# Mask constants in another expert item, and another order of scores and projection in masked steps

**Profiler page.** One profiled execution on the slowest core, in us unless ns is written; L12 is line 12 of the kernel. 1 busy time (PEld: TensorE's weight loads), 2 busy tenths in 40 slices (PEclk: granted clock), 3 DMA queues, 4 the chain that ended last, 5 costly groups with the idle time before them and its releaser, 6 DMA issues.

```text
span 448.9 us, 15250 instructions; the slowest of 8 cores (446.2 to 448.9 us)
## 1 busy us (share of the span) xinstructions
PE 390.5 (87%) x5940; PEld 318.1 (71%) x5940; DVE 270.9 (60%) x966; ACT 209.1 (47%) x525; POOL 83.6 (19%) x164
## 2 busy tenths in 40 slices
PE   7889999777789999879999999688899857888997
PEld 6667777666566677669999999565677746556686
DVE  6578888456788878572432522777564355676732
ACT  6235554524445554435556566333534332435354
POOL 5222221212122221110000210202211122122110
PEclk9689999899899999889999999999888996999999
DMA  4533346003634346000000110112210031112100
GB/s 100 119 104 88 95 120 184 14 0 85 164 76 105 89 103 191 1 2 1 2 1 7 31 37 8 37 31 56 55 38 1 1 73 36 37 44 66 38 2 25
DMA packets 61634, 25.49 MB, mean 57 GB/s; under 512 B 50555, under 2 KB 57212, under 8 KB 61564
## 3 DMA queue, kind: packets, MB, share of 16 engines
q1 hardware_dynamic: 60732, 24.26, 22.1%
q10 hardware_dynamic: 832, 0.26, 0.3%
HBM read 10.08 MB, written 0.26 MB: 23 GB/s over the span
## 4 chain that ended last, share of the span: by engine, by line
issue 78%; POOL 15%; PE 3%; DMA 1%; DVE 1%; ACT 1%; ACTq 0%; POOLq 0%; SPq 0%; DVEq 0%
POOL RSTD L468 5%; POOL PARTS L479 5%; POOL XB L474 4%; DMA W<-weights 1%; PE OB L1323 1%; POOL GATE L512 1%; PE T L1310 0%; PE A L1175 0%; ACTq L320 0%; PE MB L1124 0%; PE MB L1300 0%; PE S L1223 0%; DVE XN L560 0%; PE A L1180 0%; ACT PT L1039 0%
## 5 line engine op out<-in xcount | busy, mean ns | idle before, releaser
L609 DVE TENSOR_REDUCE NEGM<-S 128x4 f32<-128x308 f32 (+1 forms) x144 | 79.8, 572 | 10.6 <-PE S L1233 6.1
L468 POOL TENSOR_TENSOR RSTD<-VE,NHALF 128x1 f32<-128x1 f32 x55 | 30.1, 548 | 183.0 <-DVE VE L554 183.0
L984 ACT ACTIVATE PTC<-T 77x512 f32<-77x512 f32 x72 | 40.6, 591 | 48.6 <-PE T L1253 47.6
L616 DVE RECIPROCAL REC<-OB 128x128 f32<-128x128 f32 x36 | 34.4, 956 | 44.0 <-PE OB L1290 44.0
L984 ACT ACTIVATE PT<-T 128x512 f32<-128x512 f32 x72 | 40.1, 594 | 42.6 <-PE T L1268 26.3
L479 POOL TENSOR_TENSOR PARTS<-QK,PARTS 128x256 bf16<-128x256 f32 x36 | 24.1, 669 | 167.4 <-ACT PARTS L1026 167.4
L1248 PE MATMUL T<-QKS 64*77 64x128 bf16 (+1 forms) x448 | 41.9, 224 | 2.9 <-ACT PTC L984 2.0
L1039 ACT ACTIVATE PT<-T,COL 128x128 f32<-128x128 f32 x112 | 32.0, 368 | 25.3 <-PE T L1310 25.3
L991 ACT ACTIVATE XT<-A,COL 128x128 f32<-128x128 f32 x53 | 24.3, 458 | 40.6 <-PE A L1151 40.3
L1323 PE MATMUL OB<-W,PT 128*128 128x128 f32 x264 | 37.9, 289 | 5.4 <-DVE X L627 2.9
L1310 PE MATMUL T<-XT,W 128*128 128x128 f32 x304 | 41.0, 281 | 1.7 <-issue 1.2
(11 more groups left out here) (168 smaller groups left out, 710.0 us busy)
## 6 DMA issues: line engine op xcount, KB each, us to landing
QKS<-PARTS SPq DMA_DIRECT2D x212, 64.0 KB, 2.0
W<-weights SPq DMA_DIRECT2D x31, 256.0 KB, 3.5
X<-x SPq DMA_DIRECT2D x1, 320.0 KB, 3.6
ROW<-rows SPq DMA_DIRECT2D x1, 320.0 KB, 3.5
TILE<-tiles SPq DMA_DIRECT2D x1, 320.0 KB, 2.9
QKS<-PARTS ACTq DMA_DIRECT2D x4, 64.0 KB, 2.1
ROW<-rows SPq DMA_DIRECT2D x1, 256.0 KB, 2.9
out<-X SPq DMA_DIRECT2D x4, 64.0 KB, 1.6
```

The source lines that it names most:

```text
L468: nc.gpsimd.tensor_tensor(RSTD[:, p:p + 1], VE[:, p:p + 1], NHALF[:, :], ALU.pow).then_inc(sem["x_rstd"], 1)
L609: nc.vector.tensor_reduce(NEGM[:, it.n % 2, u % 2, u // 2:HH:2], S_BANK[u % 2][:, 0:4 * it.keys].rearrange("p (h k) -> p h k", h=4), AX.X, ...
L616: nc.vector.reciprocal(REC[:, :], O_BANK[:, 0:S]).then_inc(sem["rec_ready"], 1)
L984: nc.scalar.activation(probs(it)[0:it.keys, 4 * u:4 * u + 4, :].rearrange("p h s -> p (h s)"), T_BANK[u % 2][0:it.keys, :], ACT.Exp, scale ...
```

**Old kernel.**

| | before |
|---|---|
| time, median of 3 runs | 450.95 us |
| profiled execution, its time | 450.65 us |
| profiled execution, span of the slowest core | 448.9 us |
| TensorE (PE) busy | 390.5 us, 87% |
| VectorE (DVE) busy | 270.9 us, 60% |
| ScalarE (ACT) busy | 209.1 us, 47% |
| GpSimd (POOL) busy | 83.6 us, 19% |
| TensorE's granted clock, mean of that core | 0.954 |

**Computes.**

```python
# layer 0: self, cross, gated feed-forward; layer 1: self, cross, mixture of 8 experts, 2 of them per row
logits = h @ rw.T + rb
vals, idx = jax.lax.top_k(logits, K)
gates = jax.nn.softmax(vals, axis=-1)
h1 = gelu(einsum('nd,efd->enf', hf, fc1_w) + fc1_b[:, None, :])
eo = einsum('enf,edf->end', h1, fc2_w) + fc2_b[:, None, :]
...
# layer 2: self-attention with a mask by blocks of 64 (kept or not by a small router on batch 0) and a causal one
keep0 = jax.nn.sigmoid(r[0, :, 0]) > 0.5
allowed = keep0[:, None] & keep0[None, :]
scores = jnp.where(allowed_pos[None, None], scores, NEG)
scores = jnp.where(causal[None, None], -jnp.inf, scores)
...
# layer 3: self-attention with a causal mask only
scores = jnp.where(mask, scores, -jnp.inf)
```

**Change tried.** Two things change. The mask constants were all made by VectorE at the start of the first expert item (step 25). They are now made in the second (step 26), in four parts, one after each of the first four expert mixes; TensorE's wait for them moves from the start of step 26 to the first masked scores. And in a step whose own item is masked, whose item n + 2 is masked, and for which `early` doesn't hold (steps 43 and 44), TensorE makes the first pair of first scores before the projection, and VectorE takes their row maxima before the residuals.

```diff
-        MASKS_AT = next(it.n for it in ITEMS if it.kind == "moe")
+        MASKS_AT = next(it.n for it in ITEMS if it.kind == "moe") + 1
...
-            def mask_constants():
-                made = [0]
+            made = [0]
+            def mask_constants(part):
...
+                if part == 0:
+                    dve.wait_ge(sem["tiles_loaded"], 48)
+                    for a in range(2):
+                        b = slice(HALF * a, HALF * (a + 1))
+                        for k, name in enumerate(("causal", "causalT", "ident")):
+                            made_of(nc.vector.tensor_copy(BLOCK[b, k, :], tile(name)[b, b]))
...
+                    return
                 all_made()
+                if part == 3:
+                    edges_and_generators(1, FIXED, "edges_set")
+                    return
+                if part == 2:
+                    made_of(nc.vector.tensor_copy(FIXED[:, 0:4].rearrange("p (i j) -> p i j", j=2), INNER[:, :].unsqueeze(2).to_broadcast([128, 2, 2])))
...
+                    return
                 made_of(nc.vector.tensor_scalar(INNER[:, :], ENDS[:, :], -1.0, 1.0, ALU.mult, ALU.add))
...
-                if n == MASKS_AT:
-                    mask_constants()
...
                     for e in range(4):
                         mix(cur, e)
+                        if n == MASKS_AT:
+                            mask_constants(e)
...
                     reciprocals(cur)
+                    if cur.masked and far and far.masked and not early(far):
+                        row_max(far, 0)
+                        row_max(far, 1)
+                        quarter = 2
                     if new and new.att:
                         residuals(new)
                     if early(far):
                         row_max(far, 2)
                         quarter = 3
-                    elif far and far.att:
+                    elif far and far.att and not quarter:
                         row_max(far, 0)
                         row_max(far, 1)
                         quarter = 2
...
                     if it.masked and it.layer == 2:
                         pe.wait_ge(sem["mask_steps"], MASK_STEPS)
+                    elif it.masked:
+                        pe.wait_ge(sem["edges_set"], 12)
...
-                if n == MASKS_AT + 1:
-
-                    pe.wait_ge(sem["edges_set"], 12)
...
-                    project(new)
+
+                    if cur.masked and far and far.masked and not early(far):
+                        scores(far, 0)
+                        project(new)
+                    else:
+                        project(new)
                     if early(far):
                         scores(far, 2)
                     elif far and far.att:
-                        scores(far, 0)
+                        if not (cur.masked and far.masked):
+                            scores(far, 0)
                         scores(far, 1)
                     probs_times_v(cur)
```

More of the change, by code:

```diff
@@ L806, in all_made @@
                     dve.wait_ge(sem["mask_consts"], made[0])
[L808 to L816, removed]
-                all_made()
+                if part == 0:
[4 more added lines that the diff above has]
+                            made_of(nc.vector.tensor_copy(BLOCK[b, k, :], tile(name)[b, b]))
+                    for k, c in ((0, HALF - 1), (1, 0)):
+                        made_of(nc.vector.tensor_tensor(ENDS[:, k:k + 1], tile("ident")[:, c:c + 1], tile("ident")[:, c + HALF:c + HALF + 1], ALU.add))
+                    made_of(nc.vector.memset(WHOLE[:, :, :].rearrange("p l g -> p (l g)"), 0.0))
+                    return
+                all_made()
+                if part == 3:
[3 more added lines that the diff above has]
+                    made_of(nc.vector.tensor_copy(FIXED[:, 0:4].rearrange("p (i j) -> p i j", j=2), INNER[:, :].unsqueeze(2).to_broadcast([128, 2, 2])))
+                    made_of(nc.vector.tensor_scalar(SCALE[:, 4:8].rearrange("p (i j) -> p i j", j=2), INNER[:, :].unsqueeze(2).to_broadcast([128, 2, 2]),
+                                                    HIDE, None, ALU.mult))
+                    return
                 made_of(nc.vector.tensor_scalar(INNER[:, :], ENDS[:, :], -1.0, 1.0, ALU.mult, ALU.add))
@@ L824, in mask_constants @@
                     made_of(nc.vector.tensor_copy(WHOLE[:, layer, 1:3], ENDS[:, :]))
[L825 to L830, removed]
             a, b, c, d = OPENING
```

**Forecast.** The prediction took TensorE's wait for X, and the low clock behind it, as the main cost: 2.5 us idle plus 1.7 us clock is 4.2, with 1.2 from masked steps 5.4, from 450.95 to 445.6 us, range 444.4 to 447.6.

**After the run.** The kernel now needs 1.1% less time.

| | before | after |
|---|---|---|
| time, median | 450.74 us (4 runs) | 445.47 us (444.71 to 445.83, 4 runs) |
| profiled execution, its time and span | 450.65 us, 448.9 us | 445.52 us, 443.7 us |
| TensorE, busy share of the span | 87% | 88% |
| VectorE, busy share of the span | 60% | 61% |

The ratio of after to before is 0.9888, with an interval of 0.9859 to 0.9916: 5.3 us faster. In some executions of any of these kernels the cores of one die show a lower granted clock and the time is some per cent longer; every time and median from here on leaves those executions out.

The account below looks back on a forecast made before the run.

Parts of the forecast that it names:

- The idle time: First expert item: without the constants X comes about 3.5 us earlier, removing 2.5 us of TensorE's 2.94 us idle wait.
- The clock: Behind the wait in the first expert item: 3.61 us at granted clock 0.53 return to full clock, 1.7 us more gained.
- The second expert item: Four parts cost VectorE about 1.1, 0.7, 0.2 and 1.7 us; second mix still ends before its product; nothing counted.
- the way in which the forecast saw the change come out slower: Constants delay second item's mixes, TensorE pauses, its clock falls: 4.2 us lost; late stacks cost 2.2: about 451.9 us; slower 0.02.
- The masked steps: First two masked steps of layer 3: maxima and second pair of scores start earlier, 0.6 us a step, 1.2 in both.
- The step that failed: Masked steps: residuals come 0.9 us later, yet the stacks were estimated to land 0.4 us before their scores.
- the 0.9 us of delay that was forecast: Masked steps: with the order turned, the residuals come 0.9 us later.

**Why the prediction was right.**

**The main cause.** The mask constants, on VectorE ahead of the sum X, held TensorE up for 2.94 us in the first expert item, and TensorE's time there goes straight into the end. With the constants moved alone the kernel took 445.75 us beside 450.52: 4.8 us, where the whole change brought 5.3. With them moved and 48 matmuls of zeros put on TensorE at the old place of the wait it took 449.97 us beside 451.21. So it is TensorE's time that counts, not VectorE's load.

**The idle time, said to be 2.5 us: right.** The wait fell from 2.94 to 0.42 us. From the first expert item's bias product to the key means of the second every core takes 27.4 us; the cores whose clock had held took 30.0 or 30.1 before. Over the whole span, with the low clock's share taken off, the kernel with the constants moved alone is about 2.6 us shorter as a mean over cores.

**The clock, said to give 1.7 us behind the wait: the term that failed.** It was read on one core (0.53 for 3.61 us) and counted for the kernel. Of the eight cores of before, four kept a granted clock of 1.00 behind the same wait, three lost 1.6 us and one 2.9, so about 1.0 us as a mean. And the slowest core didn't gain even that: with the wait kept and filled with zeros the clock held behind it on all cores, and the kernel took 450.85 us beside 450.52, with an interval that allows a gain of 0.4 us at most. What moving the constants alone took off the time lost to the low clock (span times one less the mean granted clock) was 1.9 us as a mean over cores (18.7 to 16.8). So the size of the term came out near by luck: about 1.0 us of it is behind the wait, the rest at other places. In the profiled executions five of eight cores had a low stretch between 336 and 343 us before, and one near 333 with the constants moved alone; one execution of each can't tell a habit of the kernel from chance. That the rest of the gain comes from such stretches is argued from these sums, not shown by a run that isolates it, and why a shifted stage meets fewer of them stays open.

The Trainium skill, TensorE: Matmul & The Clock Gate, section What's actually happening, calls the clock one of two states, 1.2 or 2.4 GHz, and the place of the transition variable from run to run, as the monitor is free-running. The trace agrees, between cores of one execution: the same wait of 2.94 us had eight matmuls of 2.05 us behind it on core 5 and of 1.13 us on core 4.

**The second expert item, counted as nothing: right.** The mixes were delayed, and the second of them still ended 1.1 us before its product. With the constants in one lump ahead of that item, instead of in the gaps between mixes, TensorE idled 1.42 us for the first mix and the kernel took 449.29 us, 3.5 us more than with the four parts (445.75 us). That is, in small, the way in which the forecast saw the change come out slower; spreading is what kept it off.

**The masked steps, said to give 0.6 us each, 1.2 in both: right as a sum, wrong in its parts.** The first step became 0.75 us shorter on all cores and the second 0.05 to 0.7, in the kernel after 0.3 as a mean, so 1.1 us in both. With only the new order of scores and maxima the kernel took 449.65 us beside 450.52, with a ratio interval (0.9963 to 1.0023) that holds no change, so here the trace speaks and the time doesn't. The step that failed: the stacks of queries and keys were to land 0.4 us before their scores. They landed late: TensorE waited 0.49 to 0.75 us for them on six of eight cores after the change, and 0.32 to 0.71 us on six of eight with the order alone. The residuals, now behind 1.2 us of row maxima, start the chain of parts and DMAs that fills the stacks: on core 5 GpSimd's last part starts 2.96 us behind the step's reciprocal, where it was 2.19. That is near the 0.9 us of delay that was forecast. The gain of the first step brings the reader forward as well. How much each of the two did to the wait was not separated.

**The total.** 445.6 us was forecast, 445.47 us measured, in the range of 444.4 to 447.6. The sum is closer than its terms deserve, as the clock's term was nearly right by luck.

**What to carry to other kernels.**

Constants that nobody needs yet don't belong ahead of the one result that the busiest engine waits for. Put them in pieces into gaps of their engine that are measured, each shorter than the slack of what follows: in pieces they cost TensorE nothing, in a lump they gave back 3.5 of 4.8 us. And look at all cores before a clock's fall is priced. Here the idle time came back in full on every core, and the lower-clock time was a cost that moved about.

When an operation is put ahead of another on a shared engine, follow the one put back to its next reader in the following step. Here the order won 0.75 us in one step and lost part of it in the next, to a DMA that had been off the path.

**What was not expected of the hardware.**

The low stretches of the clock don't stay in place. With TensorE filled during the wait, the stretch from 284 to 292 us of core 0 had a granted clock of 0.57, where in the kernel before it had 1.00. That needn't come from the filling, as it is one execution of each, and core 0 of the unchanged kernel had a mean granted clock anywhere from 0.947 to 0.973 in 28 runs. The runs together say more: filling the wait held the clock behind it, and the time that the low clock took over a whole span went only from 18.7 to 18.1 us, a difference with a standard error of 0.4 us.

Moving 2.5 us of idle time away took 1.9 us off the time lost to the low clock, as a mean over the cores. Zeros of 2.84 us in its place put 0.8 us back on (16.83 to 17.65), which is twice its standard error and no more. The slowest core sets the time, and for it those zeros cost 3.5 to 4.2 us in all, where the stretch itself grew by 2.1 us. What makes the difference is not shown.
